# Splitting two weight matrices in two steps, with a new order of work, in a three-layer graph attention kernel

### What is the reference?

```python
# layer A (W is 256x256)
Wh = h @ W
e = leaky_relu((Wh @ a1)[:, :, None] + (Wh @ a2)[:, None, :], 0.2)
attention = softmax(where(adj == 0, -1e9, e), axis=2)
x = layernorm(x + elu(attention @ Wh))
# layers B (W1 256x512, H=4, F=128) and C (W2 512x256, H=1, F=256); mask = (adj > 0) | eye
def gat_layer(x, mask, W, a_src, a_dst, bias, concat):
    xl = (x @ W).reshape(B, N, H, F)
    asrc, adst = einsum('bnhf,hf->bnh', xl, a_src), einsum('bnhf,hf->bnh', xl, a_dst)
    e = leaky_relu(asrc[:, :, None, :] + adst[:, None, :, :], 0.2)
    attn = softmax(where(mask[..., None], e, -1e9), axis=1)
    out = einsum('bsdh,bshf->bdhf', attn, xl)
    return (out.reshape(B, N, H * F) if concat else out.mean(axis=2)) + bias
h = elu(gat_layer(x, mask, W1, ..., concat=True))
x = layernorm(x + gat_layer(h, mask, W2, ..., concat=False))
```

### What was edited?

W1 and W2 are rounded as soon as they are loaded, without their score columns (`round_weights`), and split likewise; the score columns are rounded and split in a second, narrow step (`round_columns`, `split_columns`), after which the projection may start (`B.split`, `C.split`). All four engines that compute get new lists of calls with new PSUM bank numbers; the order of the loads stays. ScalarE's call that loads its function table stands at the start and no longer near the end. Layer A's gates stay on GpSimd, where the subtraction of W1 now stands ahead of the third gate and the fourth gate behind graph 0's normalisation.

```diff
+        B.split, C.split = 2, 4
...
+            def split_part(L, cols, done):
+                pool.wait_ge(s_round, done)
+                pool.tensor_tensor(L.Wl[:, :, :, cols], L.W[:, :, :, cols], L.Wh[:, :, :, cols].bitcast(F32), ALU.subtract)\
+                    .then_inc(s_split, 1)
+
             def split_weights(L):
-                pool.wait_ge(s_round, L.nth - 1)
-                pool.tensor_tensor(L.Wl[:, :, :, :], L.W[:, :, :, :], L.Wh[:, :, :, :].bitcast(F32), ALU.subtract)\
-                    .then_inc(s_split, 1)
+                split_part(L, slice(2, L.F + 2), 2 * L.nth - 3)
+
+            def split_columns(L):
+                split_part(L, slice(0, 2), 2 * L.nth - 2)
...
             make_gate_a(t1)
+            split_weights(B)
             make_gate_a(t2)
-            make_gate_a(t3)
             rstd_first(t0)
             normalise_first(t0)
-            split_weights(B)
+            split_columns(B)
             finish_b1()
+            make_gate_a(t3)
             rstd_first(t1)
             diagonal(t0)
             normalise_first(t1)
+            split_weights(C)
...
             def round_weights(L):
+
                 act.wait_ge(L.s_wld, L.loads * DMA)
+                nc.scalar.activation(L.Wh[:, :, :, 2:L.F + 2], L.W[:, :, :, 2:L.F + 2], ACT.Copy).then_inc(s_round, 1)
+
+            def round_columns(L):
                 act.wait_ge(s_wab, L.cols)
-                nc.scalar.activation(L.Wh[:, :, :, :], L.W[:, :, :, :], ACT.Copy).then_inc(s_round, 1)
+                nc.scalar.activation(L.Wh[:, :, :, 0:2], L.W[:, :, :, 0:2], ACT.Copy).then_inc(s_round, 1)
...
             def project(tile, g, b, t):
...
-                    pe.wait_ge(s_split, B.nth - 1)
+                    pe.wait_ge(s_split, B.split)
```

The head of the new lists, from VectorE's score columns and TensorE's first projections:

```diff
+            inverse_sum(A, 0, 6, t0)
+            make_gate_b(t0)
             score_columns(B, 0, (2, 3), 9)
-            inverse_sum(A, 1, 6, t0)
-            inverse_sum(A, 0, 3, t0)
+            inverse_sum(A, 1, 0, t0)
+            least_row(A, 0, 3, t1)
+            least_row(A, 1, 3, t1)
+            residual_exp(0, 6, t0)
+            residual_sum(0, 6, t0)
+            residual_exp(1, 0, t0)
+            residual_sum(1, 0, t0)
+            stats(A, t0)
+            meanvar(A, t0)
+            inverse_sum(A, 0, 6, t1)
+            variance(t0)
             score_columns(B, 1, (0, 1), 13)
...
+            transpose_x1(6, t0)
+            weigh(A, 0, 3, t2)
+            weigh(A, 1, 4, t2)
+            spread(A, 0, 7, t3)
+            project(0, 1, 6, t0)
+            project(1, 1, 2, t0)
+            project(0, 0, 0, t0)
+            spread(B, 2, 5, t0)
+            spread(B, 3, 2, t0)
+            project(1, 0, 6, t0)
+            spread(B, 1, 7, t0)
             transpose_row(A, 1, 1, t3)
...
```

More of the change, by code:

```diff
@@ L359, in _ @@
             normalise_first(t1)
+            split_weights(C)
             diagonal(t1)
+            scale(3, t0)
             rstd_first(t2)
+            scale(2, t0)
             normalise_first(t2)
-            scale(2, t0)
-            scale(3, t0)
+            scale(0, t0)
             scale(1, t0)
-            scale(0, t0)
+            scale(1, t1)
+            sum_weights()
+            scale(0, t1)
+            scale(2, t1)
             diagonal(t2)
-            scale(2, t1)
             scale(3, t1)
             rstd_first(t3)
+            split_columns(C)
             normalise_first(t3)
[L372 to L375, removed]
+            low_c(1, t0)
             low_c(0, t0)
+            scale(2, t2)
             scale(3, t2)
-            low_c(1, t0)
             low_c(1, t1)
             diagonal(t3)
-            scale(2, t2)
+            scale(1, t2)
             low_c(0, t1)
             scale(0, t2)
-            scale(1, t2)
-            scale(3, t3)
+            low_c(1, t2)
             scale(0, t3)
@@ L388, in _ @@
             scale(1, t3)
-            low_c(1, t2)
+            rstd(t0)
+            scale(3, t3)
+            normalise(t0)
             low_c(0, t2)
-            rstd(t0)
-            normalise(t0)
             rstd(t1)
@@ L515, in _ @@
             load_small()
-            values(A, 0, 0, 4, t0)
-            values(A, 1, 0, 0, t0)
-            leaky_both(A, 2, t0)
+            load_table()
+            values(A, 0, 0, 5, t0)
+            values(A, 1, 0, 6, t0)
+            leaky_both(A, 0, t0)
+            copy_vectors("B0", 1)
+            values(A, 1, 0, 7, t1)
             exp_row(A, 0, t0)
             exp_row(A, 1, t0)
-            values(A, 1, 0, 3, t1)
-            values(A, 0, 0, 4, t1)
-            copy_vectors("B0", 5)
@@ L524, in _ @@
-            copy_row(A, 1, 0, t0)
-            leaky_both(A, 4, t1)
-            copy_row(A, 0, 1, t0)
+            values(A, 0, 0, 6, t1)
+            copy_row(A, 0, 7, t0)
+            leaky_both(A, 3, t1)
+            copy_row(A, 1, 7, t0)
+            round_weights(B)
+            elu_exp_first(0, 6, t0)
+            relu_first(0, 6, t0)
+            elu_exp_first(1, 0, t0)
             exp_row(A, 0, t1)
+            relu_first(1, 0, t0)
             exp_row(A, 1, t1)
-            copy_row(A, 0, 2, t1)
@@ new lines, in _ @@
+            values(A, 0, 0, 2, t2)
+            values(A, 1, 0, 7, t2)
+            elu_exp_first(0, 6, t1)
+            leaky_both(A, 5, t2)
+            relu_first(0, 6, t1)
+            elu_exp_first(1, 0, t1)
+            exp_row(A, 0, t2)
+            relu_first(1, 0, t1)
+            exp_row(A, 1, t2)
+            copy_row(A, 0, 1, t2)
+            values(A, 0, 0, 3, t3)
+            copy_row(A, 1, 5, t2)
+            values(A, 1, 0, 4, t3)
+            round_columns(B)
+            high_b(6, t0)
@@ L558, in _ @@
+            elu_exp_first(0, 3, t2)
+            relu_first(0, 3, t2)
+            elu_exp_first(1, 4, t2)
+            leaky_both(A, 7, t3)
+            relu_first(1, 4, t2)
+            round_weights(C)
+            leaky(2, 5, t0)
+            leaky(3, 2, t0)
+            exp_row(A, 1, t3)
+            exp_row(A, 0, t3)
+            leaky(1, 7, t0)
+            copy_row(A, 0, 3, t3)
             copy_row(A, 1, 1, t3)
-            leaky(2, 5, t0)
-            leaky(3, 4, t0)
-            high_b(0, t1)
+            high_b(4, t1)
@@ L579, in _ @@
[L579 to L589, removed]
+            leaky(0, 2, t0)
+            exp(1, t0)
+            elu_exp_first(0, 6, t3)
+            exp(0, t0)
+            relu_first(0, 6, t3)
+            leaky(1, 2, t1)
@@ new lines, in _ @@
+            leaky(0, 1, t1)
+            weights_copy(2, 0, t0)
+            exp(1, t1)
+            weights_copy(0, 0, t0)
+            leaky(2, 2, t1)
+            weights_copy(1, 4, t0)
+            high_b(7, t2)
+            elu_exp_first(1, 3, t3)
+            leaky(3, 6, t1)
+            relu_first(1, 3, t3)
+            exp(0, t1)
+            elu_exp(1, 5, t0)
+            exp(2, t1)
+            weights_copy(1, 0, t1)
+            exp(3, t1)
+            round_columns(C)
+            elu_exp(0, 1, t0)
@@ L590, in _ @@
+            weights_copy(0, 6, t1)
+            leaky(2, 0, t2)
+            weights_copy(2, 5, t1)
+            high_c(1, t0)
             leaky(3, 3, t2)
+            leaky(1, 4, t2)
+            leaky(0, 5, t2)
+            high_b(6, t3)
             high_c(0, t0)
-            elu_exp(1, 2, t1)
-            weights_copy(0, 6, t1)
-            leaky(2, 1, t2)
+            elu_exp(1, 1, t1)
             exp(3, t2)
-            high_c(1, t0)
-            elu_exp(0, 5, t1)
-            leaky(0, 1, t2)
+            exp(2, t2)
@@ L617, in _ @@
+            elu_exp(0, 2, t1)
+            exp(1, t2)
+            weights_copy(2, 3, t2)
+            leaky(0, 6, t3)
+            leaky_both(C, 1, t0)
+            leaky(2, 2, t3)
+            high_c(0, t1)
+            exp_row(C, 0, t0)
+            exp_row(C, 1, t0)
+            elu_exp(1, 0, t2)
+            leaky(3, 4, t3)
+            copy_row(C, 0, 6, t0)
+            copy_row(C, 1, 7, t0)
+            high_c(1, t2)
+            leaky(1, 1, t3)
             exp(0, t3)
-            copy_row(C, 1, 5, t0)
+            weights_copy(0, 0, t2)
@@ L619, in _ @@
             exp(2, t3)
             exp(1, t3)
-            weights_copy(0, 0, t3)
-            elu_exp(1, 4, t2)
+            weights_copy(1, 1, t2)
+            exp(3, t3)
+            weights_copy(0, 5, t3)
+            leaky_both(C, 4, t1)
+            weights_copy(1, 5, t3)
+            exp_row(C, 1, t1)
             elu_exp(0, 6, t2)
-            weights_copy(2, 7, t3)
-            high_c(1, t2)
-            weights_copy(1, 5, t3)
+            weights_copy(2, 0, t3)
             high_c(0, t2)
-            leaky_both(C, 4, t1)
@@ L629, in _ @@
-            elu_exp(1, 3, t3)
-            exp_row(C, 1, t1)
-            elu_exp(0, 0, t3)
+            elu_exp(0, 1, t3)
             exp_row(C, 0, t1)
-            copy_row(C, 1, 1, t1)
+            elu_exp(1, 0, t3)
+            high_c(0, t3)
+            copy_row(C, 0, 5, t1)
             high_c(1, t3)
```

(332 more changed lines are left out.)

243 lines of the change are left out of this document (20 added, 223 removed).

### Where does the old version spend its time?

One profiled execution on the slowest core, in us unless ns is written; L12 is line 12 of the kernel. 1 busy time (PEld: TensorE's weight loads), 2 busy tenths in 40 slices (PEclk: granted clock), 3 DMA queues, 4 the chain that ended last, 5 costly groups with the idle time before them and its releaser, 6 DMA issues.

```text
span 97.7 us, 2002 instructions; the slowest of 8 cores (96.8 to 97.7 us)
## 1 busy us (share of the span) xinstructions
PE 86.4 (88%) x540; PEld 74.7 (76%) x540; DVE 69.8 (71%) x301; ACT 75.3 (77%) x206; POOL 57.0 (58%) x98
## 2 busy tenths in 40 slices
PE   5498978998799989999999999999999999998700
PEld 5396846785578879998899899998888899984500
DVE  0032039999799999999987988976359279948761
ACT  3200579899993999999999999999999989377020
POOL 4007522853999475085979999953346783080580
PEclk9999999999999999999999999999999999999999
DMA  1859999999300000000000000000000002003033
GB/s 11 242 133 288 324 285 360 260 331 273 126 7 3 0 0 0 7 3 0 0 0 3 0 0 7 0 0 3 0 0 3 7 0 102 5 0 107 0 104 111
DMA packets 8298, 7.59 MB, mean 78 GB/s; under 512 B 472, under 2 KB 8032, under 8 KB 8288
## 3 DMA queue, kind: packets, MB, share of 16 engines
q1 hardware_dynamic: 8272, 7.47, 26.0%
q10 hardware_dynamic: 16, 0.00, 0.0%
HBM read 6.43 MB, written 1.05 MB: 76 GB/s over the span
## 4 chain that ended last, share of the span: by engine, by line
PE 62%; DVE 8%; DMA 7%; ACT 6%; SPq 5%; issue 4%; POOL 3%; POOLq 1%; DVEq 0%; ACTq 0%
PE PS L1120 14%; PE PS L1057 12%; PE PS L1070 12%; PE PS L1092 7%; PE PS L1110 7%; DMA WB<-L_gnn_W 7%; PE PS L1082 5%; DVE prodB L672 4%; PE PS L1099 3%; SPq L188 2%; PE PS L1129 2%; ACT PS L433 1%; POOL y L321 1%; ACT WhB L417 1%; SPq L210 1%
## 5 line engine op out<-in xcount | busy, mean ns | idle before, releaser
L328 POOL TENSOR_SCALAR probB<-probB,rdenB 128x256 f32<-128x256 f32 x32 | 15.2, 490 | 11.9 <-DVE rdenB L719 11.9
L452 ACT ACTIVATE probB<-probB,aminB 128x256 f32<-128x256 f32 x32 | 17.5, 656 | 0.0
L1120 PE MATMUL PS<-probTB,VB 128*128 128x256 f32 x64 | 16.3, 382 | 0.0
L433 ACT ACTIVATE PS<-PS,VB 128x256 f32<-128x256 f32 x32 | 14.1, 565 | 1.7 <-PE PS L1082 1.7
L288 POOL TENSOR_SCALAR gate_a<-adj_in 128x512 bf16<-128x512 int32 x4 | 7.7, 1934 | 11.2 <-DMA adj_in<-adj 11.2
L692 DVE CUSTOM_DVE_ANT_0 probB<-PS,gate_bc 128x256 f32<-128x256 f32 x32 | 12.1, 418 | 2.2 <-ACT PS L433 1.7
L1120 PEld LDWEIGHTS PS<-probTB,VB 128*128 128x128 f32 x64 | 11.0, 190 | 1.2
L452 ACT ACTIVATION_READ_ACCUMULATOR probB<-probB,aminB 128x1 f32 x32 | 11.1, 347 | 0.0
L1057 PE MATMUL PS<-WhB,inhB 128*128 128x260 f32 x32 | 10.0, 314 | 0.3 <-DVE inlB L747 0.3
L1070 PE MATMUL PS<-WhC,inhC 128*128 128x258 f32 x32 | 9.8, 307 | 0.0
L1092 PE MATMUL PS<-ident,probB 128*128 128x128 f32 x64 | 9.5, 273 | 0.0
(11 more groups left out here) (107 smaller groups left out, 241.7 us busy)
## 6 DMA issues: line engine op xcount, KB each, us to landing
xTin<-x_t SPq DMA_DIRECT2D x4, 256.0 KB, 6.3
adj_in<-adj SPq DMA_DIRECT2D x4, 256.0 KB, 6.1
xres<-x SPq DMA_DIRECT2D x4, 256.0 KB, 6.7
adjT_in<-adj_t SPq DMA_DIRECT2D x4, 256.0 KB, 7.5
out<-y SPq DMA_DIRECT2D x3, 256.0 KB, 2.2
WB<-L_gnn_W SPq DMA_DIRECT2D x2, 256.0 KB, 7.4
WC<-L_gnn_W SPq DMA_DIRECT2D x1, 512.0 KB, 8.7
WA<-L_gnn_W SPq DMA_DIRECT2D x1, 256.0 KB, 3.9
```

Source lines behind the costliest of these rows:

```text
L328: last = pool.tensor_scalar(p, p, B.rden[t.at][:, k, h:h + 1], 1.0, ALU.mult, ALU.mult)
L433: return nc.scalar.activation(PS[b][:, o:o + N], PS[b][:, 0:N], ACT.Prelu, bias=L.V[t.slot][:, k, h, 1:2], alpha=SLOPE)
L452: last = nc.scalar.activation(p, p, ACT.Exp, bias=B.amin[t.at][:, k, h:h + 1], scale=-1.0, accum_out=den[t.at][:, k, h:h + 1])
L1120: last = nc.tensor.matmul(PS[b][:, o:o + N], B.V[t.slot][:, k, h, 2:B.F + 2], B.probT[h][t.slot][:, k, :], start=(k == 0), stop=(k == NT - 1))
```

### How fast was the old version?

| | |
|---|---|
| median of 3 runs | 100.03 us (99.69 to 100.41) |
| profiled execution | 99.47 us, with a span of 97.7 us on its slowest core |
| TensorE matmul busy | 86.4 us (88%) |
| ScalarE busy | 75.3 us (77%) |
| VectorE busy | 69.8 us (71%) |
| GpSimd busy | 57.0 us (58%) |
| share of TensorE in the chain that ended last | 62% |
| granted TensorE clock, mean of the core | 0.999 |
| first projection product of layer B | 28.69 us after the start |
| rounding of W2 on ScalarE | 1.18 us at 51.18 us |
| subtraction of W2 on GpSimd | 2.42 us at 53.83 us |

### What did the forecast say?

The prediction took TensorE to bound the kernel from about 28.7 us on. At best 1.5 us won less some 0.9 us given back made 0.6 us net, so 99.4 us, with a range of 97.8 to 101.2 us.

### What happened to the run time?

Slower: a run takes 2.4% more time than it did.

The changed kernel takes 102.72 us (median, 101.74 to 103.16) against 100.22 us of the kernel before on the same chip: a ratio of 1.0242, with a 95% interval of 1.018 to 1.0304. It is slower by 2.5 us. The profiled execution took 102.62 us, with a span of 100.9 us on its slowest core.

A forecast was written before the change was run, and what follows sets the result against it.

The forecast's parts named there:

- The subtraction fits GpSimd's idle time ahead of the third gate: On GpSimd in layer A: W1's 2.38 us subtraction, before from 25.70 us, can run in idle time before the third gate.
- Graph 0's normalisation comes one to two microseconds sooner, and the first projection near 27 us: Before layer B: graph 0's sums precede most score columns on VectorE, cutting its 2.70 us wait; normalisation 1-2 us sooner.
- At best 1.5 us won: On TensorE between 14 and 28.7 us: its idle time, 0.38 + 1.14 = 1.5 us, is the most to win.
- New waits of TensorE in layer B, 0.9 us in all: In layer B: graph 3's later work and a spread right behind its projection add one or two waits, 0.5 us each.
- W2's rounding falls near ScalarE's wait of 1.71 us at 31.6 us: On ScalarE: W2's rounding leaves the stretch without idle time for near the 1.71 us gap; TensorE is not freed.
- TensorE bounds the kernel from the first projection on: From about 28.7 us: TensorE is busy 20.93 of 21.30 us, then all of 20.00 us, and no products are removed.
- The strongest way to the other side: In layer B: graph 3's late gate and ScalarE's new order open unrepaid TensorE waits, 101.2 us; slower by over 1%: 0.26.

### Why was the prediction wrong?

The forecast was 99.4 us, 0.6 us faster than before; the kernel took 102.72 us, 2.5 us slower. The main cause of the 2.5 us is a collision of two engines. The change put GpSimd's subtraction of W1 (2.36 us) beside VectorE's score columns of W1, and one column product, 0.29 us by itself, was held for 2.44 us until the subtraction ended. Graph 1's minimum, exponential and transpose came late by it, and on the slowest core TensorE stood idle for 2.55 us from 17.9 us. With only graph 2's gate and the subtraction exchanged on GpSimd the kernel took 100.14 us (0.9992 of the kernel before, 0.9955 to 1.003); with only the columns moved on VectorE it took 100.38 us (1.0003, 0.9961 to 1.0045). The rest of the change stayed in both, so the collision is shown from both sides.

The Trainium skill's page "SBUF — State Buffer", section "Who interferes with whom", states that a VectorE instruction with two SBUF inputs contends with a GpSimd instruction that reads SBUF, and that the one which comes first keeps the shared ports for its whole length while the other fully blocks. The traces agree with that rule for the subtraction (2.36 us, product 2.44 us) and for a scaling put in its place (1.05 us, product 1.12 us), and for minimum and residual, which have an operand in PSUM and kept their 0.42 us. They disagree with it for the layer A gate: it lasts 1.9 to 2.2 us and lengthens a product only to about 0.7 us. There the measurement decides; why the hold is shorter there was not tried.

Point by point:

- **The subtraction fits GpSimd's idle time ahead of the third gate.** This is the step that failed. The sum priced what the subtraction does to VectorE at nothing; it held a column product for 2.44 us. Nor did it fit the idle time: it waits for the rounding of W1 on ScalarE, so it started at 16.05 us, and the third gate, which had started at 16.82 us, came at 18.52 us (medians of the eight cores). That delay is not the loss, as with the columns moved the gate came as late, at 18.55 us. The profile before held the hint: on its slowest core two column products took 0.69 us beside the gates, where the others took 0.29 us or less.
- **Graph 0's normalisation comes one to two microseconds sooner, and the first projection near 27 us.** In the changed kernel the normalisation started at 24.12 us instead of 23.04 us and the first projection at 29.18 us instead of 27.29 us (medians of eight cores). Without the collision the normalisation started at 21.96 us with the columns moved, as forecast, but at 23.01 us with the gate exchanged. The first projection gained almost nothing: it started at 26.96 us with the columns moved and at 27.50 us with the gate exchanged. On the slowest core with the columns moved TensorE had no idle time from the transpose of the normalised input, at 25.25 us, to the projection at 27.66 us. Its list puts a weighing of layer A between them, and the last input of the projection was ready only at 27.51 us. The forecast also read the start before, 28.69 us, from the slowest core, the latest of the eight.
- **At best 1.5 us won, TensorE's idle time from 14 us to the first projection.** This term was too large, and none of it was won. The 1.5 us is that of the slowest core; the median of the eight was 0.9 us. In the changed kernel it is 3.2 us, with the columns moved 1.5 us and with the gate exchanged 1.6 us. Which of the other moves keeps it there was not tried.
- **New waits of TensorE in layer B, 0.9 us in all.** The place was right: TensorE waits 0.7 us before the spread that follows directly on its projection and 0.9 us over both such waits. As a loss it was too large, since other waits went: from the first projection to the last weighing TensorE's idle time rose from 1.20 to 1.41 us (medians of eight cores). The stretch still takes 62.99 us instead of 61.95 us, because TensorE is busy for 61.59 us instead of 60.75 us. Of these 0.84 us, 0.44 us is two transposes of graph 3 that now stand behind the first projection; the cause of the other 0.4 us is open.
- **W2's rounding falls near ScalarE's wait of 1.71 us at 31.6 us, and frees ScalarE and GpSimd but not TensorE.** This held: the rounding takes 1.08 us at 32.01 us on the slowest core.
- **TensorE bounds the kernel from the first projection on.** This held: on the slowest core it is busy for 61.64 of 63.06 us.
- **The strongest way to the other side, 101.2 us by graph 3's late gate and a full ScalarE.** The sign was right and the way was not: the hole lies ahead of the first projection, comes from VectorE, and the kernel took 102.72 us.

The sum of the medians closes: 1.9 us ahead of the first projection and 1.0 us behind it make 2.9 us, and the median core span of the profiled executions rose from 96.95 to 99.9 us. With the collision removed the kernel is level with the one before, where the forecast had it 0.6 us faster. By its stages it should even be slower, since the 1.0 us behind the first projection stays: that stretch takes 63.0 us both with the columns moved and with the gate exchanged. Over all recorded runs the median span of a core is 97.95 us with the gate exchanged and 97.5 us with the columns moved, against 97.3 us before. So the new order by itself may cost some tenths of a microsecond on most cores, which the time of the slowest core does not resolve here. The stages are read from one execution of each kernel: that of the kernel before was its fastest (99.47 us), that with the gate exchanged its slowest of ten (100.86 us).

The slow clock adds to the loss on some cores. On three of eight the granted clock fell behind the hole, to a mean of 0.80 to 0.87 from 21 to 28.7 us, and a projection of 1.04 us took 1.93 us. On one of them the way from the held product to the first projection was 1.3 us longer for it than on four cores with the full clock. With products put into the hole the clock stayed at 1.00 on all cores, but the kernel still took 102.11 us (1.0213, 1.0137 to 1.029), so the wait and not the clock carries most of the loss. The clock's part of the kernel's time is not resolved, as the added products themselves put off the transpose on three cores by 0.3 to 0.6 us; nor is it known why some cores kept their clock over the same hole.

### What carries over to other kernels?

Before work is moved into an idle stretch of GpSimd, look at which VectorE instructions run beside it: those with both operands in SBUF may be held for as long as the GpSimd instruction lasts, those with an operand in PSUM were not. In the timeline, one VectorE instruction far above the usual length of its form, ending with a GpSimd instruction, is the sign; it shows in no list of waits, since the held instruction counts as busy. Exchanging two neighbouring calls on GpSimd, or moving one call down VectorE's list, was enough to undo it.

### What did the runs show of the hardware that was not expected?

- One operand read by GpSimd is enough: a scaling of 1.05 us held a product for 1.12 us, although two operands on GpSimd had been taken for the condition.
- The hold differs by instruction: the gate, with one int32 operand and a bf16 result, lasted 2.16 us where the product beside it took 0.70 us.
- GpSimd scaled 1024 elements a partition in 1.05 us, but needs 1.92 us for the gate of 512, so its time does not follow the element count alone.
- Equal idle stretches of TensorE, 2.55 us, were followed by a slow clock on one core and by the full clock on another of the same execution.
